# Last attention step and first two feed-forward blocks written out, with two score tiles for the last batch

**Trace summary.** One profiled execution on the slowest core, in us unless ns is written; L12 is line 12 of the kernel. 1 busy time (PEld: TensorE's weight loads), 2 busy tenths in 40 slices (PEclk: granted clock), 3 DMA queues, 4 the chain that ended last, 5 costly groups with the idle time before them and its releaser, 6 DMA issues.

```text
span 578.0 us, 11456 instructions
## 1 busy us (share of the span) xinstructions
PE 517.7 (90%) x4044; PEld 350.5 (61%) x4044; DVE 390.9 (68%) x870; ACT 319.4 (55%) x457; POOL 341.1 (59%) x391
## 2 busy tenths in 40 slices
PE   6995998999999999999999999999777786899992
PEld 3884666666767676767667676767453343555551
DVE  6468786878787878778787878787776331334444
ACT  3452556565666656575656566565564562455641
POOL 6567266595959595766858595948553312242424
PEclk9999899999999999999999999999797798899998
DMA  8653111203021211112030202111010010122322
GB/s 270 140 109 82 43 34 57 69 7 100 10 78 32 77 51 36 59 49 88 5 102 10 78 30 78 33 38 33 1 33 20 2 54 18 55 99 100 110 92 108
DMA packets 29128, 35.96 MB, mean 62 GB/s; under 512 B 5720, under 2 KB 15320, under 8 KB 29080
## 3 DMA queue, kind: packets, MB, share of 16 engines
q1 hardware_dynamic: 28216, 34.37, 19.8%
q10 hardware_dynamic: 864, 0.95, 0.7%
HBM read 23.51 MB, written 8.65 MB: 56 GB/s over the span
## 4 chain that ended last, share of the span: by engine, by line
PE 60%; DVE 15%; issue 13%; POOL 5%; ACT 5%; DMA 1%; POOLq 1%; SPq 0%; DVEq 0%; ACTq 0%
PE FR L1187 21%; PE BK L1353 10%; PE BK L1187 8%; DVE nmax L1006 5%; PE SC L1310 5%; PE SC L1338 4%; PE FR L1270 3%; PE FR L1262 3%; PE FR L1381 3%; DVE lin_tm L916 2%; POOL rs L630 2%; POOL c_fm L635 2%; PE SC L1187 2%; DVE x_fm_l L993 2%; DVE rden L912 1%
## 5 line engine op out<-in xcount | busy, mean ns | idle before, releaser
L738 ACT ACTIVATE probs<-SC 128x1024 f32<-128x1024 f32 x128 | 131.1, 1024 | 103.1 <-PE SC L1338 103.0
L1006 DVE TENSOR_REDUCE nmax<-SC 128x4 f32<-128x1024 f32 x128 | 155.9, 1219 | 24.9 <-PE SC L1310 23.8
L1353 PE MATMUL BK<-probs,v_aug 128*32 128x256 f32 x1024 | 71.1, 396 | 0.6 <-ACT probs L738 0.6
L543 POOL TENSOR_TENSOR rs<-ve,minus_half 128x2 f32<-128x2 f32 x16 | 11.2, 701 | 94.3 <-DVE nm L1054 94.3
L1310 PE MATMUL SC<-k_blk,q_grp 48*128 48x512 f16 x256 | 51.2, 397 | 15.6 <-DVE nmax L1006 15.6
L1338 PE MATMUL SC<-q_grp,k_blk 64*128 64x256 f16 x512 | 51.1, 278 | 4.3 <-ACT probs L738 2.2
L827 ACT ACTIVATE probs<-SC,b_ff 128x512 f32<-128x512 f32 x64 | 39.9, 685 | 24.1 <-PE SC L1535 23.2
L1353 PEld LDWEIGHTS BK<-probs,v_aug 128*32 128x32 f32 x1024 | 27.1, 111 | 26.8 <-issue 15.5
L630 POOL TENSOR_TENSOR rs<-ve,minus_half 128x2 f32<-128x2 f32 x16 | 11.0, 689 | 47.8 <-DVE nm L1175 47.8
L1338 PEld LDWEIGHTS SC<-q_grp,k_blk 64*128 64x128 f16 x512 | 25.1, 97 | 22.7 <-ACT probs L738 6.2
L1545 PE MATMUL FR<-probs,w_u 128*64 128x512 f32 x128 | 36.7, 628 | 0.7 <-ACT probs L827 0.7
(11 more groups left out here) (229 smaller groups left out, 1546.1 us busy)
## 6 DMA issues: line engine op xcount, KB each, us to landing
x_fm<-in_x_fm SPq DMA_DIRECT2D x16, 256.0 KB, 5.4
x_tm<-in_x_tm SPq DMA_DIRECT2D x16, 256.0 KB, 5.1
x_kept<-x2b SPq DMA_DIRECT2D x16, 256.0 KB, 2.3
x_tm<-x_kept SPq DMA_DIRECT2D x16, 256.0 KB, 2.7
out<-c_fm SPq DMA_DIRECT2D x16, 256.0 KB, 2.0
c_fm<-in_c_fm SPq DMA_DIRECT2D x15, 256.0 KB, 5.8
k_blk<-k_rope SPq DMA_DIRECT2D x128, 16.0 KB, 1.8
cos_t<-rope_tables SPq DMA_DIRECT2D x8, 128.0 KB
```

The costliest lines, as they stand in the source:

```text
L738: act.activation(probs[:, j % 4], SB[:], ACT.Exp, scale=SCALE).then_inc(s_exp, 1)
L1006: dve.tensor_reduce(nmax[:, t, :, 2 * q:2 * q + 2], src[:].rearrange("p (s f) t -> p s f t", s=2), AX.X, ALU.max, negate=True).then_inc(s_ ...
L1353: mm = pe.matmul(BK[q // 2][HP * k:HP * (k + 1), (q % 2) * T:(q % 2 + 1) * T], v_aug[b % NB][:, t, HC * q + k], probs[:, j % 4, k], start= ...
```

**Old kernel.**

| what | before |
| --- | --- |
| median of 3 runs | 579.31 us |
| the profiled execution, its own time | 579.79 us |
| its span in the trace | 578.0 us |
| busy TensorE / VectorE / ScalarE / GpSimd | 90% / 68% / 55% / 59% |
| granted TensorE clock, mean of the span | 0.963 |
| the last batch's exponentials, start of the first to end of the last | 452.70 to 470.72 us |
| evictions of ScalarE that the change places among them | 0.62, 0.59, 0.38 and 0.38 us |
| table load ahead of the first GELU | 472.18 us, 1.28 us long |
| last transpose `x2_t(15)`; projection `p_ff` at the full clock | 0.65 us; 1.13 us |

**Computes.**

```python
def _L0_attn_ref(x, ...):                       # 32 heads of 8, linear attention
    qkv = relu(x @ qkv_weight.T)
    vk = einsum('bnhe,bnhd->bhed', v_pad, k)
    vk_q = einsum('bhed,bnhd->bnhe', vk, q)
    return (vk_q[..., :D] / (vk_q[..., D:] + EPS)) @ proj_weight.T + proj_bias

def _L0_xattn_ref(x, ctx, ...):                 # 16 heads of 16, softmax attention, 2-d rope
    q, k, v = x @ Wq.T, ctx @ Wk.T, ctx @ Wv.T
    attn = softmax(rope(q) @ rope(k).T * scale)
    return (attn @ v) @ Wo.T + bo

def _L0_ffn_ref(x, U1, V1, b1, U2, V2, b2):     # rank 64, hidden width 1024
    return (gelu((x @ U1) @ V1 + b1) @ U2) @ V2 + b2

x = layernorm(x + _L0_attn_ref(x, ...))
x = layernorm(x + _L0_xattn_ref(x, ctx, ...))
x = layernorm(x + _L0_ffn_ref(x, ...))
```

**Patch.** The last attention step has an order of its own on all engines. For the last batch the scores for the exponentials alternate between the two SC tiles, as no row maxima of a next batch are wanted. `wo(14)` goes to FR[0] and stands behind the last step's products; `pv(15, 6)` and `pv(15, 7)` stand behind the first two `h_ff` of block 0; `p_ff(14)` and `wo(15)` stand late in block 0; block 1 is written out and has `x2_t(15)` and `p_ff(15)` inside. ScalarE loads the GELU table right behind the last exponential. Waits that counted initial increments of `s_y3` and `s_qf_ev` count real ones.

```diff
                     if more:
-                        sp.wait_ge(s_y3, 2 * i + h + 3)
+                        sp.wait_ge(s_y3, 2 * i + h + 1)
                         fetch(i + 1, h)
...
             residual_bias(2)
-            for b in range(B):
+            for b in range(LAST):
                 step(b)
+            norm2(LAST - 2)
+            att_scale(LAST - 1)
+            att_lo(LAST - 1)
+            keep_x2(LAST - 2)
             att_scale(LAST)
             norm2(LAST - 1)
+            att_lo(LAST)
             keep_x2(LAST - 1)
-            att_lo(LAST)
             norm2(LAST)
...
                 wait(act, s_pv_mm, NQ * b + j - 3)
-                act.activation(probs[:, j % 4], SB[:], ACT.Exp, scale=SCALE).then_inc(s_exp, 1)
+                act.activation(probs[:, j % 4], (SC[j % 2] if b == LAST else SB)[:], ACT.Exp, scale=SCALE).then_inc(s_exp, 1)
...
             ev_lint(2, FR[1])
-            for b in range(B):
+            def last_step():
+                exp_chunk(LAST - 1, 7)
+                ev_shift(LAST)
+                exp_chunk(LAST, 0)
+                exp_chunk(LAST, 1)
+                ev_x2t(LAST - 2)
+                exp_chunk(LAST, 2)
+                exp_chunk(LAST, 3)
+                ev_p(LAST - 2)
+                exp_chunk(LAST, 4)
+                ev_att(LAST - 1)
+                exp_chunk(LAST, 5)
+                exp_chunk(LAST, 6)
+                exp_chunk(LAST, 7)
+
+            for b in range(LAST):
                 step(b)
-            exp_chunk(LAST, 7)
+            last_step()
+            act.preload_act_table(ACT.Gelu_apprx_tanh)
             act.sem_inc(s_gelu, 4)
...
-            act.wait_ge(s_pv_mm, NQ * B)
+            act.wait_ge(s_pv_mm, NQ * B - 2)
             gelu(0, 0)
             gelu(0, 1)
+            act.wait_ge(s_pv_mm, NQ * B)
+            gelu(0, 2)
+            gelu(0, 3)
+            gelu(0, 4)
             ev_att(LAST)
-            for f in range(2, 6):
-                gelu(0, f)
+            gelu(0, 5)
             ev_x2t(LAST - 1)
             gelu(0, 6)
+            gelu(0, 7)
             ev_p(LAST - 1)
-            gelu(0, 7)
+            ev_qf(0)
+            for f in range(5):
+                gelu(1, f)
             ev_x2t(LAST)
+            for f in range(5, NF):
+                gelu(1, f)
             ev_p(LAST)
-            with act.Fori(1, NFB) as i:
+            with act.Fori(2, NFB) as i:
                 ev_qf(i - 1)
...
-            def add2(p):
+            def add2(p, src=BK[1]):
                 dve.wait_ge(s_wo_mm, p + 1)
...
                 wait(dve, s_x2, 2 * p)
-                dve.tensor_tensor(y2[:], BK[1][:].rearrange("p (t c) -> p t c", t=TT), x1b[:, p % NB], ALU.add
+                dve.tensor_tensor(y2[:], src[:].rearrange("p (t c) -> p t c", t=TT), x1b[:, p % NB], ALU.add
                                   ).then_inc(s_wo_ev, 1)
...
             shift(0)
-            for b in range(B):
+            for b in range(LAST):
                 step(b)
-            dve.sem_inc(s_qf_ev, 1)
-            dve.sem_inc(s_y3, 2)
+            ev_shift(LAST)
+            stats2(LAST - 2)
+            turn_pv(LAST - 1, 1)
+            att_norm(LAST - 1)
+            att_turn(LAST - 1)
+            ev_p(LAST - 2)
+            turn_pv(LAST, 0)
+            add2(LAST - 1, FR[0])
             turn_pv(LAST, 1)
             att_norm(LAST)
+            stats2(LAST - 1)
             att_turn(LAST)
-            stats2(LAST - 1)
+            ev_p(LAST - 1)
             add2(LAST)
-            ev_p(LAST - 1)
             stats2(LAST)
-            ev_p(LAST)
...
                 for h in range(2):
-                    stats(y3[:, h], (s_y3, 2 * i + h + 3), st3[:, h], s_st3, mv3[:, h], s_mv3, 4 * i + 2 * h)
+                    stats(y3[:, h], (s_y3, 2 * i + h + 1), st3[:, h], s_st3, mv3[:, h], s_mv3, 4 * i + 2 * h)
                     dve.tensor_scalar(ve3[:, h], mv3[:, h, :, 1], LN_EPS, None, ALU.add).then_inc(s_ve3, 1)
...
             ffn_block(0)
+            ev_p(LAST)
             with dve.Fori(1, NFB) as i:
...
                 q, t = j // 2, j % 2
+                out = SC[j % 2] if b == LAST else SB
                 if j == 0:
                     pe.wait_ge(s_shift_ev, 2 * b + 2)
-                wait(pe, s_exp, NQ * b + j)
+                if b < LAST:
+                    wait(pe, s_exp, NQ * b + j)
+                elif j > 0:
+                    pe.wait_ge(s_exp, NQ * b + j - 1)
                 for f in range(2):
...
                         rows = slice(TR * s, TR * (s + 1))
-                        mm = pe.matmul(SB[:, 2 * s + f], k_blk[b % NB][rows, q, f, t * P:(t + 1) * P],
+                        mm = pe.matmul(out[:, 2 * s + f], k_blk[b % NB][rows, q, f, t * P:(t + 1) * P],
                                        q_grp[b % NB][rows, q], start=True, stop=True)
...
                         pe.wait_ge(s_q1_ev, b + 4)
-                if j == 4:
+                    if b == LAST:
+                        pe.wait_ge(s_pvc_ev, b)
+                if j == 4 and b < LAST:
                     wait(pe, s_wo_ev, b)
+                elif j == 4:
+                    pe.wait_ge(s_pvd_ev, b)
                 for k in range(HC):
...
-            def wo(p):
+            def wo(p, out=BK[1]):
                 if p == 0:
...
                 for t in range(TT):
-                    mm = project(BK[1], att_fm, w_o2, t)
+                    mm = project(out, att_fm, w_o2, t)
                 mm.then_inc(s_wo_mm, 1)
...
             proj1(2)
-            for b in range(B):
+            def last_step():
+                scores2(LAST - 1, 7)
+                shift_t(LAST)
+                scores2(LAST, 0)
+                scores2(LAST, 1)
+                pv(LAST - 1, 6)
+                pv(LAST - 1, 7)
+                scores2(LAST, 2)
+                x2_t(LAST - 2)
+                scores2(LAST, 3)
+                pv(LAST, 0)
+                pv(LAST, 1)
+                p_ff(LAST - 2)
+                scores2(LAST, 4)
+                scores2(LAST, 5)
+                pv(LAST, 2)
+                pv(LAST, 3)
+                scores2(LAST, 6)
+                scores2(LAST, 7)
+                pv(LAST, 4)
+                pv(LAST, 5)
+                wo(LAST - 1, FR[0])
+
+            for b in range(LAST):
                 step(b)
-            scores2(LAST, 7)
-            pv(LAST, 6)
-            pv(LAST, 7)
+            last_step()
...
                     pe.wait_ge(s_gelu, NF * i + f + k + 5)
-                    if f + k == 0:
-                        pe.wait_ge(s_qf_ev, i + 1)
+                    if f + k == 0 and isinstance(i, int) and i == 0:
+                        pe.wait_ge(s_wo_ev, LAST)
+                    elif f + k == 0:
+                        pe.wait_ge(s_qf_ev, i)
                     pe.matmul(FR[0][R * k:R * k + R, :], w_u2[:, f + k], gel[:, (f + k) % 4],
...
-                pe.wait_ge(s_qf_ev, i + 2)
+                pe.wait_ge(s_qf_ev, i + 1)
                 for h in range(2):
-                    pe.wait_ge(s_y3, 2 * i + h + 1)
+                    if not isinstance(i, int) or i > 0:
+                        pe.wait_ge(s_y3, 2 * i + h - 1)
+                    else:
+                        pe.wait_ge((s_pvc_ev, s_wo_ev)[h], B)
                     for t in range(TT):
...
             pe.wait_ge(s_p_ev, 2)
+            pe.wait_ge(s_exp, NQ * B - 1)
             h_ff(0, 0)
             h_ff(0, 1)
+            pv(LAST, 6)
+            pv(LAST, 7)
             h_ff(0, 2)
...
             h_ff(0, 5)
-            wo(LAST)
             u2_ff(0, 2)
             x2_t(LAST - 1)
-            p_ff(LAST - 1)
             h_ff(0, 6)
...
             u2_ff(0, 4)
+            p_ff(LAST - 1)
+            wo(LAST)
             u2_ff(0, 6)
+            pe.wait_ge(s_p_ev, 4)
+            h_ff(1, 0)
+            h_ff(1, 1)
+            h_ff(1, 2)
+            h_ff(1, 3)
+            u2_ff(1, 0)
+            h_ff(1, 4)
+            h_ff(1, 5)
+            v2_ff(0)
+            u2_ff(1, 2)
             x2_t(LAST)
+            h_ff(1, 6)
+            h_ff(1, 7)
+            u2_ff(1, 4)
             p_ff(LAST)
-            with pe.Fori(1, NFB) as i:
+            u2_ff(1, 6)
+            with pe.Fori(2, NFB) as i:
                 ffn_block(i)
...
```

**Effect.** Faster: a run takes 3.1% less time than it did.

The changed kernel takes 561.81 us (median of 4 runs, 559.59 to 562.48) against 579.43 us for the kernel before beside it: a ratio of 0.9691, 95% interval 0.9661 to 0.9721. The profiled execution took 562.39 us, its span is 560.6 us and the mean granted clock 0.975 (before 0.963).

The account below looks back on a forecast made before the run. What counts is how much earlier block 2 begins, as the loop behind it is packed on TensorE: 18.6 us earlier, less 3.3 for the clock, saves 15.3 and gives 564.0 us, range 560.5 to 567.5.

Parts of the forecast that it names:

- The loop of blocks stays as it is: Feed-forward loop from block 2 on: packed on TensorE, 9.88 us a block, and nothing in the change shortens it.
- The exponentials end 7.1 us earlier, near 463.6: Last attention step: with two score tiles the last exponential ends near 463.6 us instead of 470.72, 7.1 earlier.
- Block 0 nearly without a gap until 476.4, block 2 at 488.1: Blocks 0 and 1: products and projections run nearly gapless to about 476.4 us; block 2 starts at 488.1, 18.6 earlier.
- The clock takes 3.3 us back: Last step and block 0: at 0.76 clock TensorE sets the step's pace; with low-clock stretches in block 0, 3.3 us off.
- The sum of 18.6 us: Last step to block 2: how much earlier block 2 was to start, before 3.3 us were taken off for the clock.
- The strongest way to the other side: Blocks 0 and 1: late releases in every block 0 slot and low clock in both, 581.3 us; given little chance.

**Why the prediction was right.**

The forecast was 564.0 us (560.5 to 567.5), the kernel before being at 579.31. It came out at 561.81 us, a ratio of 0.9691 (0.9661 to 0.9721).

**Main cause.** TensorE takes its instructions in order, and in the last attention step, in feed-forward block 0 and before block 1 it stood before products whose inputs other engines were still making. The change puts work that is ready ahead of them. The stretch from the last batch's first scores to block 2 fell from 54.45 to 36.70 us in the profiled executions, which is the whole gain. It splits in two, by a run that kept the old order and filled the idle time with eight unused matmuls: that kernel had the full clock throughout and took 49.10 us. So 54.45 - 49.10 = 5.35 us were the low clock, and 49.10 - 36.70 = 12.4 us, at the same clock, the waits. The sums of the stretch, for the kernel with fillers and for the changed one, and between them the fillers alone (two of the eight lie ahead of the stretch):

```profile
sum 49.10, PE 41.60 PEld 21.11 DVE 14.11 ACT 24.82 POOL 15.87; mean PE 13.87 PEld 7.04 DVE 4.70 ACT 8.27 POOL 5.29
...
465.34:487.69 22.35, 5.58 (x12) 2.20 (x12) 1.00 0.03 12
...
sum 36.70, PE 34.14 PEld 18.27 DVE 13.80 ACT 24.21 POOL 17.47; mean PE 17.07 PEld 9.14 DVE 6.90 ACT 12.11 POOL 8.74
```

TensorE's own work is nearly the same in both full-clock kernels: 34.14 us busy in the changed one, 41.60 - 5.64 = 35.96 in the other (the fillers' 5.58 us and a tail of 0.06 that reaches into the stretch). Idle or filled time fell from 13.1 to 2.6 us, 10.6 of the 12.4 us. The other 1.8 us lie inside the busy time, 1.2 of them in the products behind the GELUs.

**By place.** With the new last step but blocks 0 and 1 in their old order the stretch took 49.30 us: the step is worth 5.15 us, the placements in the blocks 12.6, clock included in both. Two placements undone one at a time cost 4.9 us (last transpose and projection back ahead of block 1) and 3.5 us (output projection of the last batch back behind the sixth h product). No run undoes the others (projection of batch 14, last value products) alone. The second score tile is worth 4.9 us in the new order and 4.3 in the old; in both cases the clock of the step moved with it (1.00 for 0.90, 0.89 for 0.73), so this price is not waits alone.

**The loop of blocks stays as it is.** Forecast 9.88 us for each block, measured 9.89 (489.30 to 499.19), and 71.3 us from block 2 to the end in both kernels. Right.

**The exponentials end 7.1 us earlier, near 463.6.** They ended at 463.18 instead of 470.72, 7.5 us earlier. Right, with the table load at 463.20 hidden but for 0.29 us of TensorE's wait.

**Block 0 nearly without a gap until 476.4, block 2 at 488.1.** Block 1 began at 477.57 and block 2 at 489.30. Two gaps of 0.29 and 0.37 us and a last step that began 0.33 us later make most of the 1.2 us. Block 1, forecast at 9.88 + 1.8 = 11.7 us, took 11.73.

**The clock takes 3.3 us back.** This step failed. It had said that the packed step would run at 0.76 of the clock, so that TensorE set its pace. The changed kernel had 1.00 from the last step to the end of the loop, and TensorE was busy for 10.40 of the first 14.30 us: the 15.19 us of the forecast were a busy time that the low clock had already stretched. The clock belonged on the other side of the sum: the kernel before had three low stretches here, and 5.35 us of the gain are their loss. The sum of 18.6 us without the deduction already held that gain unnamed, as its durations were those of the full clock. Without the deduction the forecast would have been 560.7 us, 1.1 us below the measured time; with it, it stood 2.2 us above. The deduction made the total worse, and the total still held because it was small against the 18.6 us and the range was wide enough to cover either.

**The clock, by rows.** The kernel before, 480.50 to 486.50 us, behind an idle time of 3.51 us:

```profile
480.50:486.50 6.00, 5.31 (x22) 3.31 (x23) 0.69 (x1) 0.60 (x1) 0.00 (x0) 0.72 0.05 19
486.50:495.00 8.50, 5.64 (x22) 2.61 (x21) 1.68 (x7) 2.61 (x5) 3.06 (x4) 0.99 0.00 0
495.00:498.50 3.50, 3.50 (x10) 2.71 (x10) 1.12 (x2) 2.21 (x5) 0.00 (x0) 0.54 0.21 80
...
480.00:481.00 1.00, 0.50 (x4) 0.50 (x5) 0.00 (x0) 0.00 (x0) 0.45 (x1) 1.00 0.67 262
481.00:482.00 1.00, 1.00 (x8) 1.00 (x7) 0.00 (x0) 0.00 (x0) 0.00 (x0) 0.56 0.00 0
```

The wait is over (480.50 us) when the clock falls: the loss is paid by the products behind it, in windows that look 89% and, after the second wait, 100% busy. The Trainium skill, "TensorE: Matmul & The Clock Gate", section "Part 1: The HAM clock gate (the "warmup" mystery)", says that the array's clock has two levels, 1.2 and 2.4 GHz, and that the low one is the default from which activity releases it. By that page, removing idle time gives clock back as well; the run with fillers agrees, with 5.35 us. The forecast had the opposite sign.

**The strongest way to the other side**, 581.3 us with a late input in every slot of block 0 and the low clock over both blocks, did not occur in any run. What is left open is why the clock stayed up in the last step: the run with the old blocks has the same order in its last step and fell to 0.87 in it (13.62 us long, 1.0 of them the last value products that stand ahead of the block there), while the changed kernel and the two with one placement undone had 1.00 (12.13, 12.13 and 12.14 us).

**What to carry to other kernels.**

At the seam between two stages write the order of the in-order engine out by hand: put each late product behind as much ready work as its input takes to arrive, and look also at what the helper engines do ahead of that input. Price an idle gap of TensorE as its length plus the low-clock work behind it; here the clock made 5.35 of 17.75 us. To separate the two, fill the gaps of the old kernel with matmuls that nobody reads: what that saves is the clock, and the rest is the wait, as long as the fillers end before the input arrives. Compare one stretch of the trace then, and not only the totals, and look at its clock in every run: undoing one part of a change here often moved the clock too.

**What the runs showed of the hardware.**

- Adding work made a kernel faster: eight unused 128x512 matmuls in idle time took it from 578.21 to 573.35 us (ratio 0.9912, 0.9883 to 0.9941), as the granted clock stayed at 1.00 where it had been 0.73, 0.91 and 0.89.
- Behind a gap of 2.60 us in block 0 the clock stayed up in one kernel, behind gaps of 2.17, 3.13 and 3.51 us it fell in others, and in the last step the same order ran at 1.00 or at 0.87. Executions of one kernel also differ in time together with their clock: of 18 executions of the kernel before, beside the experiments, the shortest had a span of 573.0 us and a mean clock of 0.974, the longest 579.6 us and 0.958.
- The table load cost its 1.28 us and no more here. The Trainium skill, "ScalarE: Activation LUTs", section "What ACT_TABLE_LOAD costs", states about 1283 ns for the load, which the trace agrees with, and about 1380 ns of drain on top. In the changed kernel with one score tile instead of two the load starts 0.02 us after the last exponential ends, and in the kernel before the first GELU starts 0.02 us after the load ends, so no drain is to be seen ahead of it or behind, and the measurement decides:

```profile
464.40 1.02 ACT L742 ACTIVATE probs<-SC 128x1024 f32<-128x1024 f32 x1 [0.49 <-PE SC L1373]
465.44 1.28 ACT L842 ACT_TABLE_LOAD   x1
...
472.18 1.28 ACT L827 ACT_TABLE_LOAD   x1 [1.46 <-PE SC L1535]
473.48 0.69 ACT L827 ACTIVATE probs<-SC,b_ff 128x512 f32<-128x512 f32 x1
```
